# Cross-attention of a small decoder: from three score banks and two two-bank slots for the row maxima to four score banks and three one-bank slots

## The chip, the cores and the metric

One Trainium2 chip, one NeuronCore. The metric is the device time of one execution in microseconds; of several runs the median is taken.

## What is computed

A decoder layer of three sub-layers, each behind a layer norm: a state-space mixer, cross-attention on a context of 1601 rows, and a feed-forward part with experts. Only the cross-attention matters here:

```python
qp = (q @ Wq + bq).reshape(b, s, HEADS, DK).transpose(0, 2, 1, 3)   # b=8, s=256, HEADS=16, DK=8
kp = k @ Wk + bk                                                    # k: (8, 1601, 128) -> (8, 1601, 8)
vp = v @ Wv + bv
scores = jnp.einsum('bhqd,bkd->bhqk', qp, kp)
attn = jax.nn.softmax(scores, axis=-1)
out = jnp.einsum('bhqk,bkd->bhqd', attn, vp)
```

All 16 heads share one key and one value projection of 8 columns.

## The kernel before

The attention stage runs 16 passes (`PASSES`), one for each batch element and half of the heads. A pass has 8 heads times 256 queries, 2048 query columns (`GC`), against 13 key tiles of 128 (`KT`). Each score is computed twice:

- **For the maxima.** `fill_unit` puts queries on the partitions and keys on the columns. Before the change a *unit* is two PSUM banks of 512 scores (banks 0 to 3 are two slots, `SLOTS`), written by two matmuls of 64 rows (the pieces 0 and 1) and read by one VectorE reduction over 128x1024 elements (`take_unit`, L1326). The last two units of a pass hold the remaining 65 keys and are narrower (128x520). A pass has 26 units. VectorE then joins the partial maxima (L1332), GpSimd splits them into bf16 parts (L1373 to L1376), TensorE turns them (`turn_maxima`, L1443), ScalarE copies them out (L1243), and SyncE copies them by DMA beside the queries (`stack_maxima`, L1178).
- **For the softmax.** With the maxima known, `score` (L1453) and `score_rest` (L1463) form score minus maximum for one key tile and 512 query columns (j = 0 to 3) in one bank of a ring of three (`RING`, banks 4 to 6). ScalarE takes the exponential into one of three buffers (`PBUFS`, L1267). `weigh` (L1472) multiplies the four blocks of an earlier key tile (`LAG` = 2 tiles back) by the values, four fp32 matmuls of 32 output columns, into bank 7.

TensorE runs both in one order written by hand, an *iteration* for each key tile; 16 x 13 = 208 iterations. Two units of a pass further ahead are filled in each iteration (`units_beside`), `AHEAD` = 4 iterations more than a pass ahead. The matmuls of 64 rows use the upper or the lower half of the array: j = 0 and 2 one half, j = 1 and 3 the other; `fill_unit` is placed so that it uses the half that the score beside it leaves free. I call the scores s0 to s3, their second matmuls r0 to r3.

What orders the engines are semaphores. `score` waits until the exponential of the score that last used its bank is done (`fill_taken`, n - RING + 1). `fill_unit` waits until VectorE has taken the unit that last used its slot (`unit_taken`, n - SLOTS + 1). `weigh` waits for the last exponential of its tile. The exponential of j = 0 waits until its buffer has been weighed. A pass's end brings `turn_maxima` (after iteration 11), `turn_sums` (L1481, after iteration 2 of the next pass) and the ScalarE copies that go with them (L1251, L1258).

Before the first score, 34 units (one pass and 8 more) are filled and taken alone, two units at a time. I call this the prefill.

```python
after(pe, fill_taken, n - RING + 1)           # in score
after(pe, unit_taken, n - SLOTS + 1)          # in fill_unit, before piece 0
pe.wait_ge(fill_taken, score_fill(p, kt, NB - 1) + 1)    # in weigh
```

Of the kernel before, what the change touches and what calls it, by code (L numbers as in the profile page):

```python
# [43 lines left out]
NB = GC // 512  # L44
NQ = GC // P
PASSES = 2 * B
RING, SLOTS, QBUFS, PBUFS = 3, 2, 3, 3
FULL = S // 512
REST = S - 512 * FULL
MAINS = NQ * FULL  # L50
UNITS = (MAINS + NQ // 4) // 2
AHEAD = 4
LAG, SUMS_AT, RECIP_AT, TURN_AT = 2, 2, 5, 11
LOGCAP = 200.0
ROUND = 1.5 * 2.0 ** 23
TWO_PI_HI = float(np.float32(6.28125))
# [104 lines left out]
def build(nc, x, ctx_1024, W_in, W_out, dt_bias, A_log, D_skip, norm_weight, Wq, bq, Wk, bk, Wv, bv, Wo, bo,  # L161
# [5 lines left out]
    with es:  # L167
# [115 lines left out]
        QR = [scr([GC // 2], bf16) for _ in range(QBUFS)]  # L283

        PB = [Z[:, k * NT // 2:(k + 1) * NT // 2, :].rearrange("p a b -> p (a b)").rearrange("p (j c) -> p j c", j=NB) for k in range(2)]
        PB += [SQ.rearrange("p a b -> p (a b)").rearrange("p (j c) -> p j c", j=NB)]
        SCR, SCRATCH_, taken[0] = XS[:, :, :].rearrange("p a b -> p (a b)"), NT * DI, 0
        KSR = [scr([SP], bf16) for _ in range(2)]
        NMX = [scr([NQ, FULL + 1]) for _ in range(2)]
# [18 lines left out]
        CTs = Z[:, 12:16, :].rearrange("p a b -> p (a b)")[0:PARTS * NE, :].bitcast(bf16)  # L308

        PS = es.enter_context(nc.psum_tensor("PS", [P, 8, 512], f32))  # L310
        FILL, ACC = 4, 7


        sems = {}
# [776 lines left out]
        with nc.Block() as block:  # L1091
# [20 lines left out]

            def units_beside(p, kt):

                first = UNITS * (p + 1) + 2 * (AHEAD + kt)
                return range(first, min(first + 2, UNITS * PASSES))

            units_first = range(UNITS + 2 * AHEAD)

            def turn_fill(p):  # L1120

# [161 lines left out]
            @block.vector  # L1283
            def _(dve):
                s = Steps(dve, scale_vec)
                s(nc.vector.tensor_scalar(rs[:, 1, :], rs[:, 0, :], 1.0 / DI, EPS, ALU.mult, ALU.add))
                s(nc.vector.reciprocal(rs[:, 1, :], rs[:, 1, :]))
                dve.wait_ge(scale_act, 1)
                for n in range(NT):
                    last = nc.vector.scalar_tensor_tensor(X[:, n, :], XC[:, n, :], rs[:, 2, n:n + 1], X[:, n, :], ALU.mult, ALU.add)  # L1290
                last.then_inc(scaled, 1)
                dve.wait_ge(scaled, 1)
                moments(dve, norms, 1, X, BS, MV, st)
                normalise(dve, norms, 1, X, XC, MV, st, normed)
                m = Steps(dve, q_vec)

                def last_part(r):
                    tok = slice(r * TB, (r + 1) * TB)
                    dve.wait_ge(q_second, r + 1)
                    nc.vector.tensor_tensor(QP[:, 2, tok], QF[:, tok], QP[:, 1, tok], ALU.subtract).then_inc(q_parts_made, 1)  # L1300

                for r in blocks:
                    tok = slice(r * TB, (r + 1) * TB)
                    dve.wait_ge(q_first, r + 1)
                    m(nc.vector.tensor_tensor(QF[:, tok], QF[:, tok], QP[:, 0, tok], ALU.subtract))
                    if r:
                        last_part(r - 1)
                last_part(len(blocks) - 1)

                def take_unit(n):  # L1310
                    p, u = n // UNITS, n % UNITS
                    half, w = 1 - u % 2, u // 2
                    at = 2 * (n % SLOTS)
                    if u == 0:
                        after(dve, max_joined, p - 1)
                    dve.wait_ge(unit_made, n + 1)
                    NM = NMX[p % 2][:, half * NQ // 2:(half + 1) * NQ // 2, :]
                    if w < UNITS // 2 - 1:
                        q, s = 2 * w // FULL, 2 * w % FULL
                        first, second = q * (FULL + 1) + s, (2 * w + 1) // FULL * (FULL + 1) + (2 * w + 1) % FULL  # L1320
                        out = NM.rearrange("p q s -> p (q s)")[:, first:second + 1:second - first]
                        of = PS[:, at:at + 2, :]
                    else:
                        out = NM[:, :, FULL].rearrange("p (k i) -> p k i", k=2)
                        of = PS[:, at:at + 2, 0:NQ // 4 * REST].rearrange("p k (i s) -> p k i s", s=REST)
                    nc.vector.tensor_reduce(out, of, axis=AX.X, op=ALU.max, negate=True).then_inc(unit_taken, 1)  # L1326

                def join_maxima(p):

                    dve.wait_ge(unit_taken, UNITS * (p + 1))  # L1330
                    after(dve, max_split, p)
                    nc.vector.tensor_reduce(NM1, NMX[p % 2], axis=AX.X, op=ALU.min).then_inc(max_joined, 1)  # L1332

                def take_units(units):

                    for n in units:
                        take_unit(n)
                        if n > UNITS and n % UNITS == 1:
                            join_maxima(n // UNITS - 1)
                        elif n == UNITS * PASSES - 1:  # L1340
                            join_maxima(PASSES - 1)

                def invert_sums(p):

                    dve.wait_ge(sums_out, p + 1)
                    after(dve, heads_out, p)
                    nc.vector.reciprocal(rdn, FT[:, :, :, DK]).then_inc(recip_made, 1)  # L1347

                take_units(units_first)
                for p in range(PASSES):  # L1350
                    for kt in range(KT):
                        take_units(units_beside(p, kt))
                        if p and kt == RECIP_AT:
                            invert_sums(p - 1)
                invert_sums(PASSES - 1)
# [44 lines left out]
            def _(pe):  # L1400
# [7 lines left out]
                        pe.wait_ge(normed_saved, r)  # L1408
                        nc.tensor.matmul(bank(3 + r), WqS[:, :], xqT[:, (r - 1) * TB:r * TB], start=True, stop=True).then_inc(q_made, 1)

                def fill_unit(n, piece):

                    p, u = n // UNITS, n % UNITS
                    half, w = 1 - u % 2, u // 2
                    at = 2 * (n % SLOTS)
                    if piece == 0:
                        after(pe, unit_taken, n - SLOTS + 1)
                        if u == 0:
                            pe.wait_ge(queries_in[p % QBUFS], QUERIES * (p // QBUFS + 1))
                    rows = slice(HALF * half, HALF * half + QK)  # L1420
                    Q, K = QS[p % QBUFS][rows, :], KSall[rows, p // 2, :]
                    if w < UNITS // 2 - 1:
                        qt, s = (2 * w + piece) // FULL, (2 * w + piece) % FULL
                        last = nc.tensor.matmul(bank(at + piece), Q[:, qt * P:(qt + 1) * P], K[:, s * 512:(s + 1) * 512], start=True, stop=True)  # L1424
                    else:
                        for i in range(NQ // 4):
                            qt = NQ // 4 * piece + i
                            last = nc.tensor.matmul(bank(at + piece)[:, i * REST:(i + 1) * REST], Q[:, qt * P:(qt + 1) * P], K[:, FULL * 512:S],
                                                    start=True, stop=True)
                    if piece:  # L1430
                        last.then_inc(unit_made, 1)

                def fill_beside(units, piece):

                    for n in units:
                        fill_unit(n, piece)

                def turn_maxima(p):

# [42 lines left out]
                    last.then_inc(fill_made, 1)  # L1482

                pe.wait_ge(q_biased, len(blocks))
                for n in units_first[0::2]:
                    for piece in range(2):
                        fill_unit(n, piece)
                        fill_unit(n + 1, piece)
                turn_maxima(0)
                for p in range(PASSES):  # L1490
                    for kt in range(KT):
                        beside = units_beside(p, kt)
                        score(p, kt, 0)
                        fill_beside(beside[0:1], 0)
                        score_rest(p, kt, 0)
                        fill_beside(beside[0:1], 1)
                        score(p, kt, 1)
                        score(p, kt, 2)
                        score_rest(p, kt, 1)
                        score_rest(p, kt, 2)  # L1500
                        if kt >= LAG:
                            weigh(p, kt - LAG)
                        elif p:
                            weigh(p - 1, KT + kt - LAG)
                        score(p, kt, 3)
                        fill_beside(beside[1:2], 0)
                        score_rest(p, kt, 3)
                        fill_beside(beside[1:2], 1)
                        if p and kt == SUMS_AT:
                            turn_sums(p - 1)  # L1510
                        if p + 1 < PASSES and kt == TURN_AT:
                            turn_maxima(p + 1)
# [180 lines left out]
```

## Time and profile before

| | |
|---|---|
| median of 3 runs | 1005.75 us (1001.4, 1005.75, 1007.49) |
| the profiled execution | 1002.02 us, span 1000.2 us |
| TensorE busy over the span | 837.3 us (84%) |
| VectorE busy | 675.4 us (68%) |
| ScalarE busy | 601.1 us (60%) |
| mean granted TensorE clock | 0.922 |

The page of the profile gives each engine's busy time and the idle time before each group of instructions with what ended it. The stretch from 243 to 893 us is the attention stage. TensorE's busy share counts overlapping matmuls once, and a matmul's row lasts longer than the distance to the next one, so that a busy TensorE can still be losing time.

### The profile page before, as it was taken

The page shows a single profiled execution, that of the slowest core. Times are in us where ns is not written, and L with a number is a line of the kernel's source. Part 1 is how long each engine was busy: PE and PEld are TensorE (multiplying, and loading weights), DVE is VectorE, ACT ScalarE, POOL GpSimd, SP SyncE. Part 2 cuts the span into 40 slices and gives each one's busy share as a digit, 9 for nine tenths or more (in the row PEclk, how much of TensorE's full clock was granted, in tenths as well). Part 3 has the DMA queues.
Part 4 walks back from the last instruction along what each step waited for, and adds up shares of the span by engine and source line. Part 5 has one row for each costly group of instructions (what it writes and reads, how often), then busy time and mean ns, then how long its engine had stood idle before and what let it go on. Part 6 is the DMA issues. An engine that isn't in the chain of part 4 may idle for free. (4 is left out here: it accounts for less than half of the span.)

```text
span 1000.2 us, 16002 instructions
## 1 busy us (share of the span) xinstructions
PE 837.3 (84%) x5820; PEld 313.5 (31%) x5820; DVE 675.4 (68%) x977; ACT 601.1 (60%) x1144; POOL 95.1 (10%) x239
## 2 busy tenths in 40 slices
PE   2875299933559999999999999999999999884898
PEld 1543178820012222222222222222222222123445
DVE  5544778764777877878877877877877885016343
ACT  1545645523017778777777777777777777762221
POOL 2000377320000000000000000000000000000000
PEclk9987599966559999999999999999999999996899
DMA  5340000001200000000000000000000000000000
GB/s 168 118 105 1 0 2 0 0 1 49 54 1 1 14 15 2 13 16 1 14 15 2 13 15 2 13 16 1 14 15 1 13 2 1 1 1 1 9 12 21
DMA packets 19904, 18.56 MB, mean 19 GB/s; under 512 B 6904, under 2 KB 16128, under 8 KB 19840
## 3 DMA queue, kind: packets, MB, share of 16 engines
q1 hardware_dynamic: 19840, 17.70, 6.3%
q8 instruction: 41, 0.67, 0.3%
q14 instruction: 23, 0.19, 0.1%
HBM read 14.46 MB, written 2.62 MB: 17 GB/s over the span
## 5 line engine op out<-in xcount | busy, mean ns | idle before, releaser
L1326 DVE TENSOR_REDUCE XS<-PS 128x2 f32<-128x1024 f32 (+1 forms) x416 | 475.0, 1178 | 132.6 <-PE PS L1424 116.9
L1267 ACT ACTIVATE Z<-PS 128x512 f32<-128x512 f32 x556 | 306.9, 596 | 91.7 <-PE PS L1463 89.9
L1453 PE MATMUL PS<-SCR,KSall 64*128 64x512 bf16 x832 | 294.2, 384 | 15.5 <-ACT Z L1267 7.0
L1463 PE MATMUL PS<-SCR,XS 64*128 64x512 bf16 x832 | 268.0, 381 | 8.5 <-DMA SCR<-XS 8.5
L1424 PE MATMUL PS<-KSall,SCR 64*128 64x512 bf16 x768 | 219.0, 402 | 34.5 <-DVE XS L1326 21.0
L1267 ACT ACTIVATE SCR<-PS 128x512 f32<-128x512 f32 x276 | 154.8, 596 | 44.1 <-PE PS L1463 43.2
L1453 PEld LDWEIGHTS PS<-SCR,KSall 64*128 64x128 bf16 x832 | 75.3, 93 | 311.1 <-ACT Z L1267 184.8
L1472 PE MATMUL PS<-Z,Vall 128*32 128x512 f32 x1112 | 148.1, 604 | 0.0
L1424 PEld LDWEIGHTS PS<-KSall,SCR 64*128 64x128 bf16 x768 | 53.1, 95 | 74.9 <-DVE XS L1326 42.0
L1472 PE MATMUL PS<-SCR,Vall 128*32 128x512 f32 x552 | 73.5, 604 | 0.0
L1463 PEld LDWEIGHTS PS<-SCR,XS 64*128 64x128 bf16 x832 | 60.5, 95 | 17.9 <-DMA SCR<-XS 16.4
L1388 POOL TENSOR_TENSOR ONall<-XS 128x32 f32<-128x32 f32 x64 | 13.4, 241 | 399.5 <-DVE XS L1347 399.5
L1563 ACT ACTIVATE Z<-PS 128x512 f32<-128x512 f32 x20 | 11.9, 597 | 50.5 <-PE PS L1657 50.5
L1472 PEld LDWEIGHTS PS<-Z,Vall 128*32 128x32 f32 x1112 | 22.3, 107 | 59.2 <-ACT Z L1267 21.4
L1243 ACT COPY XS<-PS 48x128 bf16<-48x128 bf16 x16 | 3.9, 247 | 57.6 <-PE PS L1443 57.6
L1347 DVE RECIPROCAL XS<-XS 128x16 f32<-128x16 f32 x16 | 3.9, 245 | 50.8 <-ACTq L1260 50.8
L557 DVE COPY SCR<-PS 128x512 f32<-128x512 f32 (+1 forms) x32 | 17.5, 587 | 26.2 <-PE PS L683 23.9
L1373 POOL CAST XS<-XS 128x16 bf16<-128x16 f32 x16 | 3.2, 198 | 252.5 <-DVE XS L1332 252.5
L701 PE MATMUL PS<-identb,SCR 128*128 128x128 bf16 x104 | 9.8, 241 | 19.7 <-ACT SCR L489 18.5
L1612 DVE TENSOR_TENSOR XS<-Z,PS 128x512 f32<-128x512 f32 x16 | 11.0, 688 | 22.2 <-PE PS L1662 22.2
L1657 PE MATMUL PS<-Z,WG 128*128 x40 | 23.3, 666 | 2.3 <-ACT Z L1557 2.3
L489 ACT COPY SCR<-SCR 128x768 bf16<-128x768 bf16 (+1 forms) x24 | 16.7, 758 | 11.0 <-DVE SCR L593 11.0
(223 smaller groups left out, 853.3 us busy)
## 6 DMA issues: line engine op xcount, KB each, us to landing
SCR<-in_ctx SPq DMA_DIRECT2D x8, 768.0 KB
SCR<-q_parts SPq DMA_DIRECT2D x64, 48.0 KB
q_parts<-SCR SPq DMA_DIRECT2D x48, 32.0 KB
X<-in_x SPq DMA_DIRECT2D x2, 512.0 KB, 4.8
SCR<-q_parts SPq DMA_DIRECT2D x32, 32.0 KB
out<-X SPq DMA_DIRECT2D x4, 256.0 KB, 2.3
SCR<-q_parts SPq DMA_DIRECT2D x32, 16.0 KB
SCR<-XS SPq DMA_DIRECT2D x32, 6.0 KB
```

Of the source, the lines that this page charges most:

```text
L489: last = nc.scalar.copy(to, KPt[j].unsqueeze(2).unsqueeze(2).to_broadcast([P, 16, 2, n, DK]))
L557: nc.vector.tensor_copy(CTXT[:, 512 * q:512 * q + n], bank(CTXB[q % 2])[:, 0:n]).then_inc(ctxT_saved[q], 1)
L1267: nc.scalar.activation(PB[(p * KT + kt) % PBUFS][:, j, :], bank(fill_bank(n)), ACT.Exp).then_inc(fill_taken, 1)
L1326: nc.vector.tensor_reduce(out, of, axis=AX.X, op=ALU.max, negate=True).then_inc(unit_taken, 1)
L1388: last = nc.gpsimd.tensor_tensor(to[:, :, :, hh, :], made, by, ALU.mult)
L1424: last = nc.tensor.matmul(bank(at + piece), Q[:, qt * P:(qt + 1) * P], K[:, s * 512:(s + 1) * 512], start=True, stop=True)
L1453: nc.tensor.matmul(bank(fill_bank(n)), KSall[rows, p // 2, kt * P:(kt + 1) * P], QS[p % QBUFS][rows, j // 2 * 512:(j // 2 + 1) * 512], sta ...
L1463: nc.tensor.matmul(bank(fill_bank(n)), KSR[p // 2 % 2][rows, kt * P:(kt + 1) * P], QR[p % QBUFS][rows, j // 2 * 512:(j // 2 + 1) * 512], s ...
L1472: last = nc.tensor.matmul(PS[32 * j:32 * j + 32, ACC, :], Vall[:, p // 2, kt, :], PB[(p * KT + kt) % PBUFS][:, j, :], start=kt == 0, stop= ...
L1563: nc.scalar.activation(SG[:, k % 2, :], bank(k % 2), ACT.Silu).then_inc(gate_used[k % 2], 1)
L1612: g(nc.vector.tensor_tensor(Hb[:, k, :], SG[:, par, :], bank(2 + par), ALU.mult))
L1657: nc.tensor.matmul(bank(par), WG[:, k * P:(k + 1) * P], X3T[:, tok], start=True, stop=True)\
```

## The change

The eight banks are divided anew: banks 0 to 2 are three slots of one bank for the maxima, banks 3 to 6 a ring of four for the scores, and bank 7 stays. A unit is now one bank (one matmul, one reduction over 128x512 elements, or four narrow matmuls and one over 128x260); a pass has 52 of them. Four are filled in an iteration, `AHEAD` is 5, and 72 are filled before the first score. The value products move to the end of the iteration and follow the scores by one tile (`LAG` 1), with two exponential buffers. `turn_sums`, the reciprocals and `turn_maxima` come one iteration earlier.

```diff
-RING, SLOTS, QBUFS, PBUFS = 3, 2, 3, 3
+RING, SLOTS, QBUFS, PBUFS = 4, 3, 3, 2
-MAINS = NQ * FULL
-UNITS = (MAINS + NQ // 4) // 2
-AHEAD = 4
-LAG, SUMS_AT, RECIP_AT, TURN_AT = 2, 2, 5, 11
+RESTS_OF = 4
+MAINS = NQ // 2 * FULL
+UNITS = 2 * (MAINS + NQ // 2 // RESTS_OF)
+AHEAD = 5
+LAG, SUMS_AT, RECIP_AT, TURN_AT = 1, 1, 4, 10
...
-        FILL, ACC = 4, 7
+        FILL, ACC = 3, 7
...
-                first = UNITS * (p + 1) + 2 * (AHEAD + kt)
-                return range(first, min(first + 2, UNITS * PASSES))
+                first = UNITS * (p + 1) + 4 * (AHEAD + kt)
+                return range(first, min(first + 4, UNITS * PASSES))
+
+            def unit_place(n):
+
+                pair, piece = n % UNITS // 2, n % 2
+                half, w = 1 - pair % 2, 2 * (pair // 2) + piece
+                return n // UNITS, half, w, n % SLOTS
...
-                    if w < UNITS // 2 - 1:
-                        qt, s = (2 * w + piece) // FULL, (2 * w + piece) % FULL
-                        last = nc.tensor.matmul(bank(at + piece), Q[:, qt * P:(qt + 1) * P], K[:, s * 512:(s + 1) * 512], start=True, stop=True)
+                    if w < MAINS:
+                        qt, s = w // FULL, w % FULL
+                        last = nc.tensor.matmul(bank(slot), Q[:, qt * P:(qt + 1) * P], K[:, s * 512:(s + 1) * 512], start=True, stop=True)
...
                         score(p, kt, 0)
-                        fill_beside(beside[0:1], 0)
+                        fill_beside(beside[0:1])
                         score_rest(p, kt, 0)
-                        fill_beside(beside[0:1], 1)
+                        fill_beside(beside[1:2])
                         score(p, kt, 1)
                         score(p, kt, 2)
                         score_rest(p, kt, 1)
                         score_rest(p, kt, 2)
+                        score(p, kt, 3)
+                        fill_beside(beside[2:3])
+                        score_rest(p, kt, 3)
+                        fill_beside(beside[3:4])
                         if kt >= LAG:
                             weigh(p, kt - LAG)
                         elif p:
                             weigh(p - 1, KT + kt - LAG)
-                        score(p, kt, 3)
-                        fill_beside(beside[1:2], 0)
-                        score_rest(p, kt, 3)
-                        fill_beside(beside[1:2], 1)
```

TensorE in an iteration of pass 0 before. L1453 is `score`, L1424 a piece of a unit, L1463 `score_rest`, L1472 the value products.

```order
L1453 MATMUL PS<-SCR,KSall 128x512
L1424 MATMUL PS<-KSall,SCR 128x512
L1463 MATMUL PS<-SCR,XS 128x512
L1424 MATMUL PS<-KSall,SCR 128x512
L1453 MATMUL PS<-SCR,KSall 128x512 x2
L1463 MATMUL PS<-SCR,XS 128x512 x2
L1472 MATMUL PS<-Z,Vall 32x512 x4
L1453 MATMUL PS<-SCR,KSall 128x512
L1424 MATMUL PS<-KSall,SCR 128x512
L1463 MATMUL PS<-SCR,XS 128x512
L1424 MATMUL PS<-KSall,SCR 128x512
```

The same iteration after the change (the same lines are L1451, L1423, L1461 and L1470).

```order
L1451 MATMUL PS<-SCR,KSall 128x512
L1423 MATMUL PS<-KSall,SCR 128x512
L1461 MATMUL PS<-SCR,XS 128x512
L1423 MATMUL PS<-KSall,SCR 128x512
L1451 MATMUL PS<-SCR,KSall 128x512 x2
L1461 MATMUL PS<-SCR,XS 128x512 x2
L1451 MATMUL PS<-SCR,KSall 128x512
L1423 MATMUL PS<-KSall,SCR 128x512
L1461 MATMUL PS<-SCR,XS 128x512
L1423 MATMUL PS<-KSall,SCR 128x512
L1470 MATMUL PS<-Z,Vall 32x512 x4
```

The value products have moved behind s3, r3 and the third and fourth piece.

VectorE from the prefill into pass 0 before: the reductions of the units, and the join of the maxima of the first two passes (L1332).

```order
L1326 TENSOR_REDUCE XS<-PS 128x2 x24
L1326 TENSOR_REDUCE XS<-PS 128x8 x2
L1326 TENSOR_REDUCE XS<-PS 128x2 x2
L1332 TENSOR_REDUCE XS<-XS 128x16
L1326 TENSOR_REDUCE XS<-PS 128x2 x22
```

The same place after the change (the lines are L1328 and L1334).

```order
L1328 TENSOR_REDUCE XS<-PS 128x1 x48
L1328 TENSOR_REDUCE XS<-PS 128x4 x4
L1328 TENSOR_REDUCE XS<-PS 128x1 x2
L1334 TENSOR_REDUCE XS<-XS 128x16
L1328 TENSOR_REDUCE XS<-PS 128x1 x46
```

Each reduction of two banks has become two of one bank; the join comes after the second reduction of the next pass in both.

## Rows read from the trace of the kernel before

**Rows 1.** Busy time of each engine by stretch; PEclk is the granted TensorE clock.

```profile
core 0: us, PE busy (x) PEld busy (x) DVE busy (x) ACT busy (x) POOL busy (x), PEclk, DMA share, GB/s
250.00:300.00 50.00, 28.51 (x94) 5.00 (x93) 37.42 (x34) 3.12 (x7) 0.83 (x4) 0.50 0.11 28
500.00:600.00 100.00, 97.03 (x747) 25.28 (x739) 79.70 (x76) 77.36 (x148) 5.00 (x24) 1.00 0.04 11
```

**Rows 2.** Timeline of TensorE, one iteration: start, length, what, idle time before.

```profile
607.11 0.39 PE L1453 MATMUL PS<-SCR,KSall 64*128 64x512 bf16 x1
607.34 0.59 PE L1424 MATMUL PS<-KSall,SCR 64*128 64x512 bf16 x2
607.98 0.80 PE L1453 MATMUL PS<-SCR,KSall 64*128 64x512 bf16 x2
608.40 0.60 PE L1463 MATMUL PS<-SCR,XS 64*128 64x512 bf16 x2
608.93 1.06 PE L1472 MATMUL PS<-SCR,Vall 128*32 128x512 f32 x8
609.93 0.39 PE L1453 MATMUL PS<-SCR,KSall 64*128 64x512 bf16 x1
```

**Rows 3.** Timeline of ScalarE there: exponentials, neighbours in one row.

```profile
607.75 2.17 ACT L1267 ACTIVATE Z<-PS 128x512 f32<-128x512 f32 x4 [0.65 <-PE PS L1463]
```

**Rows 4.** Timeline of TensorE, the iteration right behind a `turn_sums`.

```profile
564.45 0.65 PE L1481 MATMUL PS<-CST,XS 128*128 128x128 f32 x4
565.04 0.39 PE L1453 MATMUL PS<-SCR,KSall 64*128 64x512 bf16 x1
565.27 0.38 PE L1463 MATMUL PS<-SCR,XS 64*128 64x512 bf16 x1
565.48 0.38 PE L1453 MATMUL PS<-SCR,KSall 64*128 64x512 bf16 x2
565.70 0.38 PE L1463 MATMUL PS<-SCR,XS 64*128 64x512 bf16 x2
566.01 1.07 PE L1472 MATMUL PS<-SCR,Vall 128*32 128x512 f32 x8
567.01 0.39 PE L1453 MATMUL PS<-SCR,KSall 64*128 64x512 bf16 x1
```

**Rows 5.** Timeline of VectorE: reductions and the reciprocal of a pass.

```profile
280.75 1.31 DVE L1326 TENSOR_REDUCE XS<-PS 128x8 f32<-128x520 f32 x2 [0.52 <-PE PS L1428]
607.78 2.35 DVE L1326 TENSOR_REDUCE XS<-PS 128x2 f32<-128x1024 f32 x2 [0.47 <-PE PS L1424]
610.61 1.22 DVE L1326 TENSOR_REDUCE XS<-PS 128x2 f32<-128x1024 f32 x1 [0.47 <-PE PS L1424]
611.91 1.16 DVE L1326 TENSOR_REDUCE XS<-PS 128x2 f32<-128x1024 f32 x1
```

**Rows 6.** Groups by line and shape, 500 to 700 us: busy, mean ns of one.

```profile
L1326 DVE TENSOR_REDUCE XS<-PS 128x2 f32<-128x1024 f32 x128 | 152.0, 1218 | 34.5 <-PE PS L1424 34.5
L1326 DVE TENSOR_REDUCE XS<-PS 128x8 f32<-128x520 f32 x12 | 8.4, 696 | 6.1 <-PE PS L1428 6.1
```

**Rows 7.** Timeline of the prefill, TensorE and VectorE.

```profile
243.13 1.04 PE L1424 MATMUL PS<-KSall,SCR 64*128 64x512 bf16 x4 [13.41 <-DMA SCR<-q_parts]
247.23 2.36 DVE L1326 TENSOR_REDUCE XS<-PS 128x2 f32<-128x1024 f32 x2 [0.71 <-PE PS L1424]
248.52 0.60 PE L1424 MATMUL PS<-KSall,SCR 64*128 64x512 bf16 x1 [0.90 <-DVE XS L1326]
250.30 2.36 DVE L1326 TENSOR_REDUCE XS<-PS 128x2 f32<-128x1024 f32 x2 [0.71 <-PE PS L1424]
292.26 0.30 PE L1443 MATMUL PS<-identb,XS 128*48 128x128 bf16 x1
```

**Rows 8.** Timeline of TensorE around a pass's end, and near the stage's end.

```profile
552.79 0.24 PE L1443 MATMUL PS<-identb,XS 128*48 128x128 bf16 x1
556.49 0.39 PE L1463 MATMUL PS<-SCR,XS 64*128 64x512 bf16 x1 [0.45 <-DMA SCR<-XS]
...
851.22 0.24 PE L1443 MATMUL PS<-identb,XS 128*48 128x128 bf16 x1
...
866.63 0.39 PE L1453 MATMUL PS<-SCR,KSall 64*128 64x512 bf16 x1 [0.47 <-ACT Z L1267]
...
869.45 0.39 PE L1453 MATMUL PS<-SCR,KSall 64*128 64x512 bf16 x1 [0.47 <-ACT Z L1267]
```

**Rows 9.** Groups by what they waited for: us in total, times, longest.

```profile
PEld PS L1463 <- DMA SCR<-XS: 16.4, 16, 2.5
```

## Prediction before the run

> **What bounds the kernel now.** I read the busy time by stretch first, then the timeline of each engine over one iteration, then the pass's end. The stretch table says TensorE is busy 97% of the attention stage at a granted clock of 1.00, the level of 2.4 GHz, VectorE 80% and ScalarE 77% [rows 1]. The timeline corrects this. An iteration takes 609.93 - 607.11 = 2.82 us [rows 2], and inside it two matmuls of 64 rows on different halves of the array start every 0.21 to 0.23 us: s3 with a piece, r3 with a piece, s0, r0 (607.11 to 607.98). Then s1 starts at 607.98 and s2, which could run beside it, only at 608.40. What it waits for is its bank of the ring of three, last used by s3: ScalarE takes the exponential of s3 first in the row at 607.75, about 0.60 long, so until 608.35 [rows 3]. Where ScalarE has no backlog, right behind a `turn_sums`, the same code shows the sequence without the wait: s1 and s2 as one pair at 565.48, r1 and r2 at 565.70, the value products 0.31 later, and the next iteration 1.00 later, at 567.01 [rows 4]. So TensorE loses 0.42 us in each iteration to the ring, and its floor is 2.82 - 0.42 = 2.40 us.
>
> Near the end of the stage no units are left to fill, and an iteration still takes 869.45 - 866.63 = 2.82 us, with the wait for ScalarE before s2 [rows 8]. The ring's loop sets the period there alone.
>
> **The order and the ring.** With four banks s2 waits for the exponential of the previous s2, which is out by a wide margin. Let s0 and its unit start at 0. From the spacings of [rows 2, 4]: r0 at 0.23, s1 and s2 at 0.45, r1 and r2 at 0.66, s3 at 0.87, r3 at 1.09, value products at 1.40, next s0 at 2.40. ScalarE starts about 0.03 after the 0.38 of an r matmul: e0 at 0.64, then (2.17 - 0.60)/3 = 0.52 apart at most [rows 3], so the last ends at 0.64 + 1.57 + 0.60 = 2.81, that is 0.41 into the next iteration. s3 needs it at 0.87 + 2.40 = 3.27; the value products, which follow by one tile, need it at 1.40 + 2.40 = 3.80: 1.0 us of cover. Two exponential buffers suffice as well: e0 needs the products of two tiles back, which TensorE has finished before it starts s0 of this tile. ScalarE's own load, 4 x 0.52 = 2.1, stays under 2.40. I cost the smaller `PBUFS` and `LAG` at nothing; were the cover gone, the price would be what ScalarE is late, at most one exponential, 0.5 an iteration.
>
> **The units.** This is where a new wait comes in. A reduction of two banks lasts 1.218 us [rows 6], but two back to back take 2.35 or 2.36, so they start 1.14 apart [rows 5]; one of 520 elements lasts 0.696 [rows 6], two take 1.31, so they start 0.61 apart [rows 5]. One of 512 I put at 0.69 long and 0.605 apart. Four of them are 2.42 us, against 2 x 1.14 = 2.28 now: VectorE is nearly full. A one-bank unit has this loop: TensorE fills it, VectorE starts 0.44 after the matmul started (the piece of 607.34 is taken at 607.78 [rows 2, 5]), reads for 0.69, and TensorE goes on 0.07 later (reduction from 247.23 to 248.45, matmul at 248.52 [rows 7]). With three slots the fourth unit of an iteration waits for the first: started at 0, its slot is free at 0.44 + 0.69 + 0.07 = 1.20, where TensorE's order had it at 1.09. Behind that fill on TensorE are queued the value products and the next s0, so the iteration is 1.20 + 0.31 + 1.00 = **2.51 us**. The other waits on slots have room: the second unit needs the third of before, taken at about 2.34, and comes at 2.74. VectorE's 2.42 fits in with 0.09 to spare. 832 - 72 = 760 units remain for the stage, 190 iterations: 190 x (2.82 - 2.51) = 58.9 us.
>
> Here a rule of the Trainium skill speaks against the change. The rows show two reductions of 520 elements in 1.31 us where each lasts 0.696: they overlap [rows 5, 6]. The page "VectorE: DVE Perf Modes", section "The DRAIN you can't avoid", says that after each Vector operation the next does not start before the pipeline is empty, and its rules for authors say to keep the number of operations small. By that the spacing would be the whole length; the sum by the one is 2.51 an iteration, by the other 4 x 0.69 = 2.76. I take the rows; the other is a rival below.
>
> **The end without units.** The last 208 - 190 = 18 iterations have none. In array halves: s0 at 0, r0 beside s1 at 0.21, s2 beside r1 at 0.43, r2 beside s3 at 0.64, r3 at 0.86, products at 1.17, next at 2.17; ScalarE's 2.1 just fits. 18 x (2.82 - 2.17) = 11.7 us. At the very end one value product less follows, but its last exponential is later: a loss of 0.9.
>
> **The prefill.** It runs at a clock of 0.50, the level of 1.2 GHz, after TensorE waited 13.41 us for DMA [rows 1, 7]. Two units take 250.30 - 247.23 = 3.07 us, because with two slots VectorE waits 0.71 in each round. From 243.13 to the turn at 292.26 it is 49.1 us [rows 7]. With three slots a slot's loop is 0.61 + 0.69 + 0.07 = 1.37, 0.46 for each unit, under VectorE's 0.605, so VectorE sets it: 64 wide reductions by 0.605, four narrow ones (260 elements, 0.35 by the slope of the two lengths), a join of 0.12, 0.61 to the first and 0.69 of the last: 41.6 us. Gain 7.5. `AHEAD` = 5 costs its four more units inside that.
>
> **The pass's end.** The turn in iteration 11 came one iteration before the score_rest that needs the maxima: turned at 552.79, landed at 556.49, 3.7 us later, with a wait [rows 8], 16.4 us over 16 passes of which 2.5 are the start [rows 9]. Now two iterations, 5.0 us, lie between: that wait goes. `turn_maxima` costs 0.2 and `turn_sums` 0.6 (564.45 to 565.04 [rows 4]) on TensorE as before. But so far part of this was paid by the ring's wait, which vanished in the iteration behind: a pass lasts (851.22 - 552.79)/8 = 37.30 us [rows 8], 0.64 over 13 x 2.82. Now 0.2 + 0.6 + 0.1 for what the join and the reciprocal (0.12 and 611.91 - 610.61 - 1.14 = 0.16 [rows 5]) exceed VectorE's slack, less 0.1 for the narrow units: 0.8. Loss 15 x 0.16 = 2.4. `stack_maxima` passes no other DMA in SyncE's queue; the join comes in iteration 8, and GpSimd's four steps of about 0.2 us are done before the turn behind iteration 10.
>
> **Sum.** 58.9 + 11.7 - 0.9 + 7.5 - 2.4 = 74.8 us. 1002.0 - 74.8 = 927.2 against the profiled execution, which is 3.7 under the median shown; in proportion the median comes to 930.
>
> **Rivals.**
> - *The order's floor.* If the handoffs are a little shorter than I read, the fourth unit never waits: 2.40 an iteration, 190 x 0.11 = 21 less, 909. For it: only 0.11 us decides. Against: each of the three terms was read where the receiver stood idle.
> - *VectorE becomes the bound.* If one-bank reductions start 0.69 apart instead of 0.605, an iteration is 2.76: 190 x 0.25 = 47.5 more, 6 more in the prefill, and some 4 less since the pass's end then hides behind VectorE: 979. Values between give 940 to 979. Against: the 0.61 of [rows 5].
> - *Slower than before.* Each reduction might start only when the previous one has ended and its own handoff is through, 0.69 + 0.07 = 0.76 apart, since twice as many now have a wait for TensorE ahead of them. A pass is then 48 x 0.76 + 4 x 0.50 + 0.5 = 39.0 us, 1.7 over the 37.3 of today, 14.6 times 25; the prefill costs 4.5 more and the end gives back 11.7: about 1023. It decides from a spacing of 0.74. Against: two-bank reductions wait on a semaphore each as well, and still overlap.
> - *Nothing moves.* If the 0.42 before s2 were not the ring but ScalarE's load or a limit of the array, the period would stay, and with the prefill's gain it would be 998. Against: [rows 4] show the pair running at once.
>
> **How the numbers follow.** Forecast (2.45 to 2.60 an iteration, 919 to 947): 0.62. The floor: 0.12. VectorE's bound: 0.18, half of it under 957. Slower: 0.04. Nothing moves: 0.04. The range 907 to 957 holds the first two and half of the third, 0.83. A measurement of this kernel tells about 1% from no change; faster by more than that 0.92, within it 0.04, slower 0.04.
>
> **What would show it.** The iteration at 600 us: s1 and s2 starting together; the fourth piece some 0.1 behind r3 with a wait on VectorE; products, then s0, 2.51 after the last. Reductions 0.605 apart, VectorE busy over 95%. The first turn at 284.8, the last 18 iterations at 2.17, no wait for the stacked maxima but the first. The prediction is wrong if the spacing of the reductions is above 0.63, or if a score or the products wait for ScalarE in each iteration.

## Result and the profile after

The changed kernel takes 922.85 us (median of 4 runs, 920.11 to 925.41), the kernel before in the same comparison 1006.26 us: a ratio of 0.9185 (0.9163 to 0.9207). Forecast were 930 us, with 907 to 957. The profiled execution took 924.34 us, 77.7 less than the 1002.02 before; forecast were 74.8 less.

The busy table of the same stretch, against [rows 1]:

```profile
core 0: us, PE busy (x) PEld busy (x) DVE busy (x) ACT busy (x) POOL busy (x), PEclk, DMA share, GB/s
500.00:600.00 100.00, 100.00 (x841) 31.65 (x839) 95.10 (x165) 84.45 (x168) 5.11 (x25) 1.00 0.04 11
```

TensorE reads 100% now where it read 97%, and VectorE 95% where it read 80%. Neither number says how much is left: TensorE still loses 0.09 us an iteration, as follows. The timeline of TensorE over one iteration, against [rows 2] (L1451 is `score`, L1461 `score_rest`, L1423 a unit, L1470 the value products):

```profile
628.12 0.39 PE L1451 MATMUL PS<-SCR,KSall 64*128 64x512 bf16 x1
628.12 0.39 PE L1423 MATMUL PS<-KSall,SCR 64*128 64x512 bf16 x1
...
628.56 0.38 PE L1451 MATMUL PS<-SCR,KSall 64*128 64x512 bf16 x2
628.78 0.38 PE L1461 MATMUL PS<-SCR,XS 64*128 64x512 bf16 x2
...
629.21 0.38 PE L1461 MATMUL PS<-SCR,XS 64*128 64x512 bf16 x1
629.30 0.39 PE L1423 MATMUL PS<-KSall,SCR 64*128 64x512 bf16 x1
629.62 1.06 PE L1470 MATMUL PS<-Z,Vall 128*32 128x512 f32 x8
630.61 0.39 PE L1451 MATMUL PS<-SCR,KSall 64*128 64x512 bf16 x1
```

s1 and s2 start as a pair (one row, x2, 0.38 long; before it was 0.80). The last unit starts at 629.30, not beside r3 at 629.21: it waits for the first one, started 1.18 us earlier. The value products follow 0.32 later, the next s0 another 0.99: 2.49 us an iteration.

ScalarE, against [rows 3], and VectorE, against [rows 5], from their timelines:

```profile
648.69 2.07 ACT L1273 ACTIVATE Z<-PS 128x512 f32<-128x512 f32 x4 [0.43 <-PE PS L1461]
```

```profile
606.52 0.21 DVE L1334 TENSOR_REDUCE XS<-XS 128x16 f32<-128x64 f32 x1
606.65 6.17 DVE L1328 TENSOR_REDUCE XS<-PS 128x1 f32<-128x512 f32 x10
612.99 9.97 DVE L1328 TENSOR_REDUCE XS<-PS 128x1 f32<-128x512 f32 x16 [0.18 <-PE PS L1423]
```

ScalarE idles 0.43 us before each four exponentials. Sixteen reductions lie in 9.97 us, (9.97 - 0.68)/15 = 0.62 apart, which is a quarter of the iteration. They can be closer, as the prefill shows, against [rows 7]:

```profile
242.10 1.01 PE L1423 MATMUL PS<-KSall,SCR 64*128 64x512 bf16 x3 [13.47 <-DMA SCR<-q_parts]
242.72 31.45 DVE L1328 TENSOR_REDUCE XS<-PS 128x1 f32<-128x512 f32 x54 [9.65 <-PE PS L1423]
283.86 0.30 PE L1441 MATMUL PS<-identb,XS 128*48 128x128 bf16 x1
```

Of the 54, four are narrow (0.35); the others lie (31.45 - 0.68 - 1.4)/49 = 0.60 apart. The prefill runs from 242.10 to 283.86, 41.8 us.

TensorE at two turns in neighbouring passes, then the stage's end, against [rows 8]; the last row is the group of the page that answers to [rows 9]:

```profile
645.39 0.24 PE L1441 MATMUL PS<-identb,XS 128*48 128x128 bf16 x1
...
678.39 0.24 PE L1441 MATMUL PS<-identb,XS 128*48 128x128 bf16 x1
...
802.82 0.39 PE L1451 MATMUL PS<-SCR,KSall 64*128 64x512 bf16 x2
804.87 0.39 PE L1451 MATMUL PS<-SCR,KSall 64*128 64x512 bf16 x2
807.11 0.39 PE L1451 MATMUL PS<-SCR,KSall 64*128 64x512 bf16 x2
...
L1461 PEld LDWEIGHTS PS<-SCR,XS 64*128 64x128 bf16 x832 | 62.3, 95 | 50.0 <-DMA SCR<-XS 3.3
```

A pass is 33.00 us (before 37.30), the iterations without units 2.05 and 2.24 in turn, 2.15 on average (before 2.82), and of the wait for the stacked maxima only the one at the start is left, 3.3 us (before 16.4).

### The profile page after: what moved, and what is told of

The parts are those of the page before. It is cut to its first block and busy times, and to the rows that moved or that the text cites. A ratio compares the mean times of both kernels' runs of the same rounds, so it can differ in the third digit from the quotient of the medians.

```text
span 922.4 us, 16411 instructions
## 1 busy us (share of the span) xinstructions
PE 800.8 (87%) x5812; PEld 337.0 (37%) x5820; DVE 698.3 (76%) x1393; ACT 582.1 (63%) x1144; POOL 94.7 (10%) x239
## 5 line engine op out<-in xcount | busy, mean ns | idle before, releaser
L1328 DVE TENSOR_REDUCE XS<-PS 128x1 f32<-128x512 f32 (+1 forms) x832 | 498.7, 663 | 36.1 <-PE PS L1423 34.3
L1273 ACT ACTIVATE Z<-PS 128x512 f32<-128x512 f32 x832 | 429.8, 602 | 73.8 <-PE PS L1461 71.2
L1423 PE MATMUL PS<-KSall,SCR 64*128 64x512 bf16 x768 | 268.9, 403 | 14.1 <-DMA SCR<-q_parts 13.5
L1461 PE MATMUL PS<-SCR,XS 64*128 64x512 bf16 x832 | 232.1, 378 | 2.8 <-DMA SCR<-XS 2.8
L1451 PE MATMUL PS<-SCR,KSall 64*128 64x512 bf16 x832 | 234.3, 381 | 0.0
L1470 PE MATMUL PS<-Z,Vall 128*32 128x512 f32 x1664 | 221.6, 605 | 0.6 <-ACT Z L1273 0.6
L1451 PEld LDWEIGHTS PS<-SCR,KSall 64*128 64x128 bf16 x832 | 59.2, 94 | 174.8 <-ACT Z L1273 149.0
L1423 PEld LDWEIGHTS PS<-KSall,SCR 64*128 64x128 bf16 x768 | 59.0, 94 | 104.7 <-DVE XS L1328 69.7
L1461 PEld LDWEIGHTS PS<-SCR,XS 64*128 64x128 bf16 x832 | 62.3, 95 | 50.0 <-DMA SCR<-XS 3.3
L1470 PEld LDWEIGHTS PS<-Z,Vall 128*32 128x32 f32 x1664 | 32.8, 107 | 49.7 <-ACT Z L1273 39.7
L1560 ACT ACTIVATE Z<-PS 128x512 f32<-128x512 f32 x20 | 11.9, 597 | 50.3 <-PE PS L1654 50.3
L845 ACT ACTIVATE SCR<-PS 128x512 f32<-128x512 f32 x16 | 9.6, 597 | 21.2 <-remote 17.8
L1666 PE MATMUL PS<-WD,XS 128*128 128x128 f32 x160 | 18.9, 277 | 4.1 <-DVE XS L1612 4.1
```

The source lines that it names most:

```text
L1273: nc.scalar.activation(PB[(p * KT + kt) % PBUFS][:, j, :], bank(fill_bank(n)), ACT.Exp).then_inc(fill_taken, 1)
L1423: last = nc.tensor.matmul(bank(slot), Q[:, qt * P:(qt + 1) * P], K[:, s * 512:(s + 1) * 512], start=True, stop=True)
L1451: nc.tensor.matmul(bank(fill_bank(n)), KSall[rows, p // 2, kt * P:(kt + 1) * P], QS[p % QBUFS][rows, j // 2 * 512:(j // 2 + 1) * 512], sta ...
L1461: nc.tensor.matmul(bank(fill_bank(n)), KSR[p // 2 % 2][rows, kt * P:(kt + 1) * P], QR[p % QBUFS][rows, j // 2 * 512:(j // 2 + 1) * 512], s ...
L1470: last = nc.tensor.matmul(PS[32 * j:32 * j + 32, ACC, :], Vall[:, p // 2, kt, :], PB[(p * KT + kt) % PBUFS][:, j, :], start=kt == 0, stop= ...
L1666: last = nc.tensor.matmul(bank(6)[:, t * D:(t + 1) * D], Hb[:, k, t * P:(t + 1) * P], WD[:, k, :], start=k == 0, stop=k == HT - 1)
```

## Experiments

All were timed in alternation with the kernel before on the same chip. Their ratios to it are compared; the changed kernel itself ran again beside three of them (472 columns, the turn one iteration later, units 4 iterations ahead): 924.74 us, 0.9207 (0.9183 to 0.9231).

### Three score banks again

```diff
-RING, SLOTS, QBUFS, PBUFS = 4, 3, 3, 2
+RING, SLOTS, QBUFS, PBUFS = 3, 3, 3, 2
```

> The changed kernel with a ring of three score banks again (bank 6 stays unused); order, three one-bank slots and lag as changed. Ring theory: s3 now waits for the exponential of s0 (r0 at 0.23, its exponential 0.64 to 1.24), so s3 starts at 1.29 instead of 0.87, and the iteration is 1.29 + 0.22 + 0.31 + 1.00 = 2.82 us with units and about 2.8 without: 923 + 190 x 0.33 + 18 x 0.65 = 997 us. Rival, that the finer units and not the fourth bank brought the gain: 2.5 us an iteration and 923 to 935.

1001.74 us, 0.9969 (0.9948 to 0.9989). TensorE's timeline of one iteration:

```profile
599.92 0.39 PE L1451 MATMUL PS<-SCR,KSall 64*128 64x512 bf16 x1
...
601.21 0.39 PE L1451 MATMUL PS<-SCR,KSall 64*128 64x512 bf16 x1 [0.25 <-ACT Z L1273]
...
601.75 1.06 PE L1470 MATMUL PS<-Z,Vall 128*32 128x512 f32 x8
602.75 0.39 PE L1451 MATMUL PS<-SCR,KSall 64*128 64x512 bf16 x1
```

s3 starts 1.29 after s0, and the iteration is 2.83 us, as worked out. Of the 5 us above the expectation the trace shows about 3: a pass is 37.48 us (33.00 in the changed kernel), 0.19 more than 13 times 0.33 would add, in 15 passes. That lies in the iteration with the narrow units, which is 2.21 in the changed kernel while here it is as long as the others (value products at 610.22 and 613.05). The rest is within the spread of the runs (997.75 to 1003.32). Without the fourth bank nearly all of the gain is gone.

### The value products in the middle again

```diff
+                        if kt >= LAG:
+                            weigh(p, kt - LAG)
+                        elif p:
+                            weigh(p - 1, KT + kt - LAG)
                         score(p, kt, 3)
                         fill_beside(beside[2:3])
                         score_rest(p, kt, 3)
                         fill_beside(beside[3:4])
-                        if kt >= LAG:
-                            weigh(p, kt - LAG)
-                        elif p:
-                            weigh(p - 1, KT + kt - LAG)
```

> The changed kernel with the value products back between r2 and s3; ring of four, three slots, lag 1 stay. The four units of an iteration then follow each other with no value products between: third, fourth, first at 1.00, 1.23, 1.45, and the second waits until the third is taken, 1.00 + 0.44 + 0.69 + 0.07 = 2.20, instead of starting at 1.66. Slot-loop theory: iteration 2.40 + 0.54 = 2.94 us, 923 + 190 x 0.45 = 1008 us. Rival, that only the ring matters and VectorE sets the period at four reductions: 2.49 as now, 923 us.

996.41 us, 0.9917 (0.9888 to 0.9946). TensorE's timeline:

```profile
599.73 0.39 PE L1451 MATMUL PS<-SCR,KSall 64*128 64x512 bf16 x1
...
600.40 0.38 PE L1461 MATMUL PS<-SCR,XS 64*128 64x512 bf16 x1
600.91 0.39 PE L1423 MATMUL PS<-KSall,SCR 64*128 64x512 bf16 x1
...
601.66 1.06 PE L1470 MATMUL PS<-Z,Vall 128*32 128x512 f32 x8
602.66 0.39 PE L1451 MATMUL PS<-SCR,KSall 64*128 64x512 bf16 x1
```

The fourth unit in a row starts at 600.91, 0.51 behind the r0 that it should run beside, and the iteration is 2.93 us. The time is 12 us under the expectation. What a pass costs beyond 13 iterations (0.57 us in the changed kernel, below) does not appear here: a pass is 37.89, which is 0.20 less than 13 x 2.93 = 38.09. Together that is 0.77 in each of 15 passes, 11.5 us. The 1% that is left is the shorter prefill's. With three one-bank slots, a ring of four in the old order is worth nothing by itself: the order is as necessary as the bank.

### Two one-bank slots

```diff
-RING, SLOTS, QBUFS, PBUFS = 4, 3, 3, 2
+RING, SLOTS, QBUFS, PBUFS = 4, 2, 3, 2
```

> The changed kernel with two one-bank slots (bank 2 unused). Slot-loop theory: the third unit waits for the first (1.20), the fourth for the second (taken at 1.81), value products at 2.12, iteration 3.12 us; the prefill 0.69 a unit instead of 0.605, 6 us more: 923 + 190 x 0.63 + 6 = 1049 us. Rival, VectorE's rate alone: 2.49 us and 923 us.

1038.14 us, 1.0337 (1.0308 to 1.0366). TensorE's timeline:

```profile
601.83 0.39 PE L1451 MATMUL PS<-SCR,KSall 64*128 64x512 bf16 x1
...
603.08 0.39 PE L1423 MATMUL PS<-KSall,SCR 64*128 64x512 bf16 x1
...
603.68 0.39 PE L1423 MATMUL PS<-KSall,SCR 64*128 64x512 bf16 x1 [0.21 <-DVE XS L1328]
604.00 1.06 PE L1470 MATMUL PS<-Z,Vall 128*32 128x512 f32 x8
605.00 0.39 PE L1451 MATMUL PS<-SCR,KSall 64*128 64x512 bf16 x1
```

The third unit starts 1.25 and the fourth 1.85 after the first (1.20 and 1.81 were worked out), in an iteration behind a join; the undisturbed ones are 3.09 us. The time is 11 us under the expectation: the iteration is 0.60 longer than in the changed kernel and not 0.63, and a pass is 40.45 us, 0.28 over 13 x 3.09 where the changed kernel has 0.57. With the ring and the order of the changed kernel, one slot less makes it slower than the kernel before.

### The kernel before with one-bank units

```diff
-RING, SLOTS, QBUFS, PBUFS = 3, 2, 3, 3
+RING, SLOTS, QBUFS, PBUFS = 3, 4, 3, 3
```

with the units of one bank as in the change, and nothing else of it.

> The kernel before with one-bank units in four slots, all else as before: ring of three, value products in the middle, lag 2, three exponential buffers, 4 iterations ahead. Ring theory: s2 still waits for the exponential of s3, iteration 2.82 us with and without units, pass 37.3 us; only the prefill is shorter (68 units by 0.605 instead of 49.1 us, 10 us less): 996 us. Rival, that smaller units bring the gain: 2.5 us an iteration, 935 us. If one-bank reductions cost more where they share the engine, it is above 1006.

992.47 us, 0.9881 (0.9855 to 0.9907). TensorE's timeline:

```profile
600.27 0.39 PE L1452 MATMUL PS<-SCR,KSall 64*128 64x512 bf16 x1
...
601.14 0.80 PE L1452 MATMUL PS<-SCR,KSall 64*128 64x512 bf16 x2
...
602.09 1.06 PE L1471 MATMUL PS<-Z,Vall 128*32 128x512 f32 x8
603.09 0.39 PE L1452 MATMUL PS<-SCR,KSall 64*128 64x512 bf16 x1
```

The 0.80 of s1 and s2 and the 2.82 us of [rows 2] are back to the hundredth. From the first turn (282.5) to the copy of the last accumulator (883.57) it is 601.1 us, in the kernel before 601.0. Doubling the number of reductions costs nothing there, and the gain is the prefill's, 10.5 us.

### Shorter reductions: 472 and 384 of 512 columns

```diff
-                        out, of = NM[:, w // FULL, w % FULL:w % FULL + 1], bank(slot)
+                        out, of = NM[:, w // FULL, w % FULL:w % FULL + 1], bank(slot)[:, 0:472]
```

These tell the slot's loop from VectorE's rate.

> The changed kernel, whose wide reductions read 472 of the 512 columns (40 keys of each block are left out of the maxima). Each is 0.042 us shorter. Slot-loop theory: the loop from the first unit to the fourth gets 0.04 shorter, the iteration 2.45: 190 x 0.042 = 8 us less than the changed kernel, plus 3 us in the prefill, where VectorE's rate does set the time: 912. Rival, VectorE's rate sets the iteration: four reductions are 0.17 shorter, so it falls to the floor of the order, 2.40: 17 + 3 = 20 us less, 903.

912.91 us, 0.909 (0.9067 to 0.9114), 11.8 less than the changed kernel beside it. The value products of neighbouring iterations on TensorE's timeline:

```profile
612.56 1.06 PE L1470 MATMUL PS<-Z,Vall 128*32 128x512 f32 x8
615.02 1.07 PE L1470 MATMUL PS<-Z,Vall 128*32 128x512 f32 x8
617.47 1.06 PE L1470 MATMUL PS<-Z,Vall 128*32 128x512 f32 x8
```

2.45 us: the iteration got shorter by the 0.04 of one reduction, not by the 0.17 of four.

> The changed kernel, whose wide reductions read 384 of the 512 columns (128 keys of each block are left out of the maxima). Each is 0.13 us shorter, so the first unit is taken 1.05 after its start and the fourth, due at 1.09, never waits. Slot-loop theory: the iteration stops at the floor of the order, 2.40 us, 190 x 0.09 = 17 us less, and 68 x 0.13 = 9 less in the prefill: 924 - 26 = 898 us. If another wait stands behind it, the iteration stays above 2.40. If VectorE's load mattered apart from the loop, the pass's end would gain too: under 895.

896.19 us, 0.8929 (0.8894 to 0.8964). TensorE's timeline, then VectorE's busy share (third of the engines) in the stretch from 500 us:

```profile
604.45 0.39 PE L1423 MATMUL PS<-KSall,SCR 64*128 64x512 bf16 x1
...
605.54 0.38 PE L1423 MATMUL PS<-KSall,SCR 64*128 64x512 bf16 x1
605.54 0.38 PE L1461 MATMUL PS<-SCR,XS 64*128 64x512 bf16 x1
605.85 1.06 PE L1470 MATMUL PS<-Z,Vall 128*32 128x512 f32 x8
606.85 0.39 PE L1451 MATMUL PS<-SCR,KSall 64*128 64x512 bf16 x1
...
500.00:600.00 100.00, 100.00 (x875) 33.02 (x871) 79.45 (x171) 87.58 (x175) 4.97 (x24) 1.00 0.05 14
```

The fourth unit starts 1.09 after the first, beside r3, with no wait, and the iteration is 2.40 us, the floor of the order. VectorE is 79% busy instead of 95%, and a pass (31.76 us) still costs about 0.6 us beyond its 13 iterations: apart from the loop, VectorE's load took nothing that shows.

### The turn one iteration later

```diff
-LAG, SUMS_AT, RECIP_AT, TURN_AT = 1, 1, 4, 10
+LAG, SUMS_AT, RECIP_AT, TURN_AT = 1, 1, 4, 11
```

> The changed kernel with turn_maxima behind iteration 11 instead of 10. If the 3.7 us from the turn to the landing of the stacked maxima is a matter of the DMA alone, the score_rest of the next pass waits: s0 of the next pass starts 2.49 + 0.17 after the turn, r0 is due at 2.9 and can start at 3.7, 0.8 us in each of 15 passes: 12 us more than the changed kernel, 935. Rival, that the slack of VectorE or ScalarE takes it up: within 2 us of the changed kernel.

928.97 us, 0.926 (0.9236 to 0.9284), 4.2 more than the changed kernel beside it, where 12 were expected. Its waits say that TensorE's weight loads stood before `score_rest` for the stacked maxima in every pass:

```profile
PEld PS L1461 <- DMA SCR<-XS: 12.8, 16, 3.2
```

12.8 - 3.3 = 9.5 us in 15 passes for the weight loads, which run ahead of the matmuls; a pass is 33.38 us instead of 33.00, 5.7 us in all. The wait is there, as said, but smaller: 5.7 us and not 12. The 3.7 us from turn to landing were read where the copy of the turned maxima stood behind an exponential: its DMA was issued 0.91 after the turn in the kernel before (553.70 behind 552.79) and is issued 0.61 after it in this run (652.64 behind 652.03), which leaves 0.5 us a pass. In this run the maxima have landed 3.39 after the turn (655.42). Who takes up the last 0.1 was not tried.

### Units 4 and 3 iterations ahead

```diff
-AHEAD = 5
+AHEAD = 4
```

> The changed kernel with units 4 iterations ahead instead of 5: 68 units in the prefill instead of 72. VectorE sets the prefill, so it is 4 x 0.605 = 2.4 us shorter; one iteration more has units at the end (2.49 instead of 2.16), 0.33 more: 2.1 us less, 921. The join of the maxima comes in iteration 9, some 2 us before the turn behind iteration 10, so no wait there. Rival, a wait for the split maxima at the turn: up to 1 us in each of 15 passes, 935.

923.43 us, 0.9185 (0.9152 to 0.9219), against 924.74 and 0.9207: not to be told apart. In the profile the prefill is 2.4 us shorter (the turn at 282.1 behind a first reduction at 243.38; 284.0 behind 242.85 in the changed kernel of the same chip), and from the first turn to the last it is 493.1 us against 493.0. So the step is there in the trace and about as large as worked out, and the timing cannot show it. Of the versions here that compute everything it is the only one whose trace is shorter than the changed kernel's by more than 1 us in the attention stage (567.1 against 569.5).

> The changed kernel with units 3 iterations ahead. The prefill is 8 x 0.605 = 4.8 us shorter, two more iterations have units (0.7). The join of the maxima now comes in iteration 10 itself, done about 1.9 us after its start; GpSimd's four steps take until 3.1, the turn is due at 2.5: a wait of 0.6 us in each of 15 passes, 9 us: 924 - 4.1 + 9 = 929 us. Rival, that the wait is absorbed: 920 us.

927.65 us, 0.9242 (0.9207 to 0.9277). The timeline of all engines around a turn: the join, GpSimd's last step, and TensorE:

```profile
343.39 0.21 DVE L1334 TENSOR_REDUCE XS<-XS 128x16 f32<-128x64 f32 x1
...
344.50 0.22 POOL L1378 TENSOR_TENSOR XS<-XS 128x16 bf16<-128x16 f32 x1
344.77 0.24 PE L1441 MATMUL PS<-identb,XS 128*48 128x128 bf16 x1 [0.45 <-POOL XS L1378]
```

The turn waits for the split maxima, and a pass is 33.51 us. Five iterations ahead is one more than the order needs, three is one too few.

### Value products two tiles back

```diff
-RING, SLOTS, QBUFS, PBUFS = 4, 3, 3, 2
+RING, SLOTS, QBUFS, PBUFS = 4, 3, 3, 3
-LAG, SUMS_AT, RECIP_AT, TURN_AT = 1, 1, 4, 10
+LAG, SUMS_AT, RECIP_AT, TURN_AT = 2, 2, 5, 10
...
+        PB += [SQ.rearrange("p a b -> p (a b)").rearrange("p (j c) -> p j c", j=NB)]
```

> The changed kernel with the value products two tiles back and three exponential buffers, turn_sums and reciprocals one iteration later as in the kernel before. If the cover of 1.0 us at a lag of one tile is real, nothing moves: 923 to 926. If the lag of one costs something in the pass (the copy of the accumulator now stands ahead of the exponentials and waits for the products), it gets up to 0.3 us a pass faster: 919.

923.43 us, 0.9194 (0.916 to 0.9227): the same as the changed kernel, within 0.2%. The shorter lag and the missing third buffer cost nothing.

## Why the prediction held, step by step

Of the profiled execution's 77.7 us, the attention stage (from the first unit's matmul to the copy of the last accumulator, 650.1 us before, 568.9 now) gave 81.2, and the rest of the kernel took 3.5 back.

- **The ring** was the bound, and 2.40 us the floor of the order. Shown from both sides: three banks bring 2.83 us back in either order, and with the reductions out of the way the iteration is 2.40. The rivals "nothing moves" and smaller units as the cause fall with that and with the 601.1 us of the one-bank kernel.
- **The unit's loop** was worked out as 1.20 + 0.31 + 1.00 = 2.51 us; it measures 1.18 + 0.32 + 0.99 = 2.49 in the one shown, and 2.495 on average. 190 iterations by 2.82 - 2.495 are 61.8 us where 58.9 were forecast. That it is the loop through one slot, and not VectorE's rate, is shown by the reduction of 472 columns (2.45 us), and the same arithmetic gave the iteration of the wrong order (2.94 forecast, 2.93) and of two slots (3.12, 3.09).
- **The rate of reductions** was put at 0.605 apart and is 0.60 in the prefill. The rivals with 0.69 and 0.76 fall (the second would have been about 1021.5 us by its own terms, not 1023: with 0.76 the prefill costs 2.9 us more than before, not 4.5). The Trainium skill ("VectorE: DVE Perf Modes", section "The DRAIN you can't avoid") says that the next operation does not start until the pipeline is empty, and in the same paragraph that one which is not held starts earlier. The prediction took the first sentence for the whole rule; with the second, the section does not speak against the change. The traces show such an earlier start: each reduction lasts 0.68 and they start 0.60 apart, as [rows 5, 6] showed for 520 elements.
- **The end without units**: 2.17 forecast, 2.15 measured, 18 iterations, 12.1 us.
- **The prefill**: 41.6 forecast, 41.8 measured. Its gain is 7.4 of 7.5.
- **The pass's end** is the term that was mis-sized most. I had 0.8 us beyond 13 iterations, a loss of 2.4 us against before. It is 33.00 - 13 x 2.495 = 0.57, a gain of 15 x 0.07 = 1.1. The difference is the iteration with the four narrow units: I took 0.1 off for it, and it is 2.21 us (products at 601.61 and 603.82 in the trace), 0.28 off. Not only its slots come free early: s1 starts 0.26 behind s0 there (602.87 behind 602.61) instead of 0.44, since a narrow unit leaves its half of the array sooner. The wait for the stacked maxima went as said; keeping the turn at 11 brings back 4 us.
- **The two ends of the stage** were mis-sized too. For the last product I took off 0.9 us; measured against the sum of the other terms, almost nothing was lost there. For the first iterations, which still run at a granted clock near 0.50, I counted nothing. From the first turn to the second it is 36.74 us before, 2.26 over the 34.48 of 12 iterations at a later pass's pace (37.30 - 2.82), and 31.52 now, 3.51 over the 28.01 of 11 (33.00 - 2 x 2.495): 1.2 us lost.
- **Lag and buffers** at nothing: shown.
- **The sum of the stage**: 61.8 + 12.1 + 7.4 + 1.1 - 1.2 = 81.2, with 1.1 for the pass's end.
- **Outside the stage** I had counted nothing. Of the 3.5 us lost, 4.4 lie behind the stage (106.9 us before, 111.4 now), below.

So the profiled execution is 2.9 us under the 927.2 worked out: the stage gave 6.4 more, the rest took 3.5. The median is 7 under the forecast of 930; besides those 2.9, 2.8 are my scaling up to the median of before (927.2 to 930), and the changed kernel's profiled execution lies 1.5 over its own median (both of these are within the spread of the runs).

## What to carry to other kernels

Where one engine's order is written by hand, draw one iteration with each buffer's loop (fill, handoff, read, handoff back) and ask which loop is longer than the distance between its two fills: that distance depends on the order, so banks and order have to be chosen together. Here the bank in the old order and the new order without the bank gave nothing beyond the prefill (in the latter the ring's wait just moved from s2 to s3), both together 8%. A busy share of 97% or 100% on TensorE showed none of this; the spacing of starts did.

## What the runs showed of the hardware

The feed-forward part behind the stage has the same instructions in both kernels but not the same clock, and this comes in two pieces. The busy tables below are of stretches of 10 us; the granted clock is the third number from the end. First the kernel before, whose stage ends with a copy at 893.26:

```profile
893.20:903.20 10.00, 6.17 (x52) 5.77 (x52) 5.76 (x9) 4.41 (x8) 0.83 (x4) 1.00 0.00 1
903.20:913.20 10.00, 4.12 (x21) 3.19 (x21) 8.52 (x49) 3.66 (x7) 0.00 (x0) 0.66 0.01 2
913.20:923.20 10.00, 3.59 (x29) 3.49 (x29) 5.35 (x19) 2.18 (x4) 0.00 (x0) 0.64 0.00 0
```

The profiled execution of the changed kernel (its stage ends at 811.00). These two stretches are as far from the end of the execution as the last two above:

```profile
825.40:835.40 10.00, 7.01 (x31) 6.08 (x32) 5.66 (x34) 4.05 (x7) 0.00 (x0) 0.50 0.01 2
835.40:845.40 10.00, 3.81 (x18) 3.71 (x18) 5.16 (x18) 1.79 (x3) 0.00 (x0) 0.50 0.00 0
```

And the other execution of the changed kernel, which ran beside the experiments (its stage ends at 811.75), at the same distance from its end as the first stretch above:

```profile
813.40:823.40 10.00, 7.16 (x48) 7.00 (x48) 5.82 (x9) 3.83 (x6) 0.83 (x4) 0.83 0.00 0
```

- **Right behind the stage**, the kernel before keeps the full clock of 2.4 GHz for 10 us. In both executions of the changed kernel the clock is 0.83 there: from about 4 to 6 us behind the stage it is at 0.50, the level of 1.2 GHz. In both kernels TensorE has only the 0.65 us of `turn_sums` to do in the 3.2 us behind that copy; in the changed kernel it also waited 0.64 us before the last value products. The layer norm that follows is reached 1.6 us later in both. Why the clock falls earlier is open.
- **Further on**, TensorE mostly waits for VectorE (it is busy 4.1 and 3.6 of 10 us in the second and third stretch of the kernel before), and the clock falls to 1.2 GHz in all three. In the profiled execution of the changed kernel it stays at 0.50 through both stretches. From the last step of that layer norm (L149, L148 in the kernel before) to the first reduction of the router (L1578, L1581 before) it is 12.0 us there, and 8.9 in the kernel before and in the other execution of the changed kernel.

The two make 1.6 + 3.1 us of the 4.4 (0.2 are gained back behind them). The other execution, without the second piece, took 108.7 us for the part behind the stage, against 111.4 and, in the kernel before, 106.9. The second piece is thus a difference between executions of one kernel and belongs to their spread (920.11 to 925.41); the first stands in both executions of the changed kernel.
